# Narrow key tiles placed between wide ones in a causal attention stage

### What does this kernel compute?

```python
attn = jnp.einsum('bhtd,bhsd->bhts', q, k) * hs ** (-0.5)
causal_mask = jnp.arange(T)[None, :] <= rows
...
full_attn = padded_causal.at[:, :, rows, cols_f].set(future_attention)
full_attn = jnp.where(full_mask, full_attn, NEG)
sm = jax.nn.softmax(full_attn, axis=-1)
sm_causal = jnp.where(causal_mask, sm[..., :T], 0.0)
...
causal_x = jnp.einsum('bhts,bhsd->bhtd', sm_causal, v)
new_x = (causal_x + future_x).transpose(0, 2, 1, 3).reshape(B, T, D)
```

### What does the change do?

The units of a half are gone through in another order: wide, narrow, wide, narrow. The product that ends the accumulation of a half is then that of key tile 2 or 4, no longer 3 or 7. The order of the maxima, the steps within a unit and the amount of work are as they were.

```diff
 HALVES, HB = 2, 4
-UNITS = [(half, s) for half in range(HALVES) for s in range(HB * (half + 1))]
+UNITS = [(0, s) for s in (0, 3, 1, 2)] + [(1, s) for s in (0, 7, 1, 6, 2, 5, 3, 4)]
+LAST_KEYS = (2, 4)
...
                     last = nc.tensor.matmul(c.PS[32 * h:32 * h + 32, 6, o:o + w], c.VG[:, g % 2, s, h, :],
                                             c.PT[:, u % 2, h // 2, h % 2, 0:w],
-                                            start=(s == 0), stop=(s == HB * (half + 1) - 1))
+                                            start=(s == 0), stop=(s == LAST_KEYS[half]))
```

### What does the profiler show before the change?

One profiled execution on the slowest core, in us unless ns is written; L12 is line 12 of the kernel. 1 busy time (PEld: TensorE's weight loads), 2 busy tenths in 40 slices (PEclk: granted clock), 3 DMA queues, 4 the chain that ended last, 5 costly groups with the idle time before them and its releaser, 6 DMA issues. The chain is left out here.

```text
span 1749.7 us, 36330 instructions
## 1 busy us (share of the span) xinstructions
PE 1463.4 (84%) x13008; PEld 882.3 (50%) x13008; DVE 1136.4 (65%) x2662; ACT 697.8 (40%) x942; POOL 433.5 (25%) x733
## 2 busy tenths in 40 slices
PE   5786899999999576749999998999985885497797
PEld 3443466666666333313443433444425782397697
DVE  3898455555554478858786876787826765564467
ACT  2221222222222043464565665566572441614414
POOL 1454000000000133341322322322222432606402
PEclk8898799999999888967998999999997896698899
DMA  3100000000000033341111111111003215511203
GB/s 113 44 1 0 1 0 0 0 0 0 0 0 1 14 96 114 126 92 24 33 26 20 33 26 20 30 28 20 2 2 128 91 37 139 113 52 51 50 3 51
DMA packets 91944, 69.24 MB, mean 40 GB/s; under 512 B 50080, under 2 KB 72480, under 8 KB 91552
## 3 DMA queue, kind: packets, MB, share of 16 engines
q1 hardware_dynamic: 90992, 66.75, 15.7%
q10 hardware_dynamic: 816, 0.59, 0.1%
HBM read 43.79 MB, written 23.13 MB: 38 GB/s over the span
## 5 line engine op out<-in xcount | busy, mean ns | idle before, releaser
L1151 DVE TENSOR_REDUCE MP<-PS 128x1 f32<-128x512 f32 (+3 forms) x768 | 383.1, 550 | 117.8 <-PE PS L1293 80.1
L1269 ACT ACTIVATE PT<-PS 128x1024 f32<-128x1024 f32 (+3 forms) x384 | 290.8, 811 | 164.8 <-PE PS L1339 164.1
L1289 PE MATMUL PS<-KS,QS 96*128 96x512 bf16 (+3 forms) x768 | 242.0, 349 | 27.1 <-DMA KS<-qk_parts 21.9
L1339 PE MATMUL PS<-QS,KS 99*128 99x512 bf16 (+3 forms) x768 | 193.0, 336 | 12.9 <-issue 7.9
L1234 POOL TENSOR_SCALAR_AFFINE_SELECT PT<-PT 128x256 f32<-128x256 f32 x256 | 102.0, 406 | 371.7 <-ACT PT L1269 370.0
L680 DVE TENSOR_TENSOR HH<-PS,SG 128x1024 f32<-128x1024 f32 x72 | 88.2, 1225 | 146.6 <-PE PS L774 135.7
L728 ACT ACTIVATE SG<-PS 128x1024 f32<-128x1024 f32 x72 | 72.9, 1023 | 254.8 <-PE PS L768 254.8
L1289 PEld LDWEIGHTS PS<-KS,QS 96*128 96x128 bf16 x768 | 71.5, 99 | 204.1 <-DVE MP L1151 110.1
L1316 PE MATMUL PS<-PT,VG 128*32 128x512 f32 (+3 forms) x1536 | 165.5, 503 | 5.8 <-POOL PT L1234 5.2
L757 PEld LDWEIGHTS PS<-WD,HH 128*128 128x128 f32 x1152 | 138.7, 192 | 30.6 <-issue 30.6
L774 PE MATMUL PS<-HT,WU 128*128 128x512 f32 x288 | 137.3, 599 | 10.7 <-DVE HH L680 10.7
(11 more groups left out here) (286 smaller groups left out, 2434.2 us busy)
## 6 DMA issues: line engine op xcount, KB each, us to landing
future_v<-VF SPq DMA_DIRECT2D x8, 1024.0 KB, 4.4
VF<-future_v SPq DMA_DIRECT2D x8, 1024.0 KB, 6.0
qk_parts<-PARTS SPq DMA_DIRECT2D x24, 256.0 KB, 2.6
QS<-qk_parts SPq DMA_DIRECT2D x96, 64.0 KB
KS<-qk_parts SPq DMA_DIRECT2D x96, 64.0 KB
XR<-ht_mid SPq DMA_DIRECT2D x8, 512.0 KB, 18.8
h<-H SPq DMA_DIRECT2D x8, 256.0 KB, 2.4
H<-h SPq DMA_DIRECT2D x8, 256.0 KB, 2.9
```

The source lines that it names most:

```text
L1151: nc.vector.reduce_max(c.MP[:, t, half, h:h + 1], c.PS[:, max_bank(u), 0:w], X_AXIS).then_inc(max_taken, 1)
L1269: nc.scalar.activation(c.PT[:, u % 2, p, :, 0:w], c.PS[:, 2 * p:2 * p + 2, 0:w], ACT.Exp).then_inc(exp_done, 1)
L1289: last = nc.tensor.matmul(c.PS[:, bank, 0:w], c.QS[0:KM, slot, h, t * P:(t + 1) * P], c.KS[0:KM, slot, h, 512 * half:512 * half + w], star ...
L1339: mm = nc.tensor.matmul(c.PS[:, h, 0:w], c.KS[0:KA, g, h, s * P:(s + 1) * P], c.QS[0:KA, g, h, first:first + w], start=True, stop=True)
```

### What were the times without the change?

| what | value |
|---|---|
| time, median of 3 | 1756.06 us (1754.45 to 1761.74) |
| the profiled execution: its time / its span | 1752.75 / 1749.7 us |
| PE busy | 1463.4 us, 84% |
| DVE / ACT / POOL busy | 1136.4 / 697.8 / 433.5 us |
| the attention stage, first to last value product (L1316) | 810.2 to 1314.3 us |
| PE and DVE busy from 800 to 1320 us | 489.5 and 377.9 us of 520 |

### Did it help?

Run time went up by 1.3%.

The kernel after takes 1774.56 us (median of 4, 1769.45 to 1781.37), the kernel before 1755.26 us beside it. The ratio is 1.0129, 95% interval 1.0094 to 1.0164: it is slower by 1.3%. Its profiled execution took 1773.59 us, with a span of 1771.5 us.

A forecast was written before the change was run, and what follows sets the result against it. The prediction took TensorE to bound the attention stage (busy 489.5 of 520 us). Gains of 10, 4 and 4 us less losses of 10 and 4 us made it 4 us faster: 1752 us, range 1737 to 1770 us.

The forecast's parts named there:

- The wait of 0.20 us before the last product: End of each of 16 groups: a 512-wide last unit's exponential and mask lengthen TensorE's wait by 0.65 us, 10 us slower.
- Spreading the narrow steps: Across each of 16 groups: the ring of three banks absorbs more of the TensorE-VectorE mismatch, 0.6 us each, 10 us faster.
- The prediction's own way to the other side: Narrow steps 5 and 7 beside the widest maxima stall on VectorE: about 1767 us; slower by over 0.5% had chance 0.22.
- Step 10 isn't masked any more: Late in a group: that unit's product no longer waits behind the splitting of the shift on GpSimd, 4 us faster.
- The shift rows get 2 us more to arrive: End of a group: wide last steps give the shift rows some 2 us more before the next group, 4 us faster.
- The large gaps: Gaps of 4.68 us between sequences, expected to stay as they were.
- Smaller losses where the narrow steps meet wide maxima: Within groups, where narrow steps stand beside wide maxima: some 4 us slower.
- Terms of -10, -4 and -4 us: The three predicted gains: spread narrow steps 10 us, unmasked step 10 4 us, more time for the shift rows 4 us.
- the +10 us for the tail: End of each group: the predicted loss from the longer wait before the last product, 10 us over 16 groups.

### Why was the prediction wrong?

The prediction was 1752 us with a range of 1737 to 1770 us; the kernel took 1774.56 us, 19.3 us more than the kernel before beside it (ratio 1.0129).

The main cause is that TensorE waits for the chain of exponential and mask at both ends of a group of four heads. The wait before a group's last product grew from 0.20 to 0.80 us, 9.9 us over the 16 groups, and in ten of the fifteen passages from group to group 0.44 us less of score matmuls saved nothing, 4.4 us: 14.3 of the 19.5 us by which the stage grew. Three measurements bear this out. With the last two units exchanged, so that the last is as wide but needs no mask, the wait before the last product was 0.23 us in place of 0.80 and the kernel took 1767.48 us. With the reductions of VectorE halved in both kernels the new order was still 19.5 us slower (1755.08 against 1735.55 us), so full-width reductions are not what makes it slower. And in the new order with those reductions, leaving out the mask of the first unit and exchanging the last two brought 1755.08 down to 1744.01 us, with the wait at 0.23 us and the passage 0.21 us shorter. That the other half of the passage's loss is the exponentials' is worked out from the recorded waits; no run took them away. With full reductions the missing first mask made the passage only 0.06 us shorter, since there VectorE holds the product nearly as long as the mask does.

Point by point:

- **The wait of 0.20 us before the last product grows to about 0.9 us, 10 us more.** Right in mechanism and size: it was 0.80 us, up to 0.90 in the last four groups, 9.9 us in all.
- **Spreading the narrow steps takes 0.6 us off each group, 10 us.** This is the step that failed. The prediction treated the losses of the old order to VectorE, about 1 us a group, as one sum that mixing would shrink. The old order did lose nearly that: with halved reductions a regular group got 0.77 us shorter. But the new order loses as much, 0.78 us. Over the stage, from first to last product, halving brought the old order 10.2 us and the new one 9.5 us. So of the 10 us from mixing next to nothing came. Where waits went from the steps after the first (0.36 us), others came at steps 3 to 5 and 7 (0.68 us; 0.33 of it is gone with halved reductions), where the narrow units of steps 3, 5 and 7 stand beside maxima of 3 to 4 tiles' width. The prediction's own way to the other side, that the narrow steps beside wide maxima stall on VectorE as the old ones did and only the longer tail is left, about 1767 us, had this right, but not the beginning of a group.
- **What no term held: the beginning of a group.** Step 0 has no product of an earlier unit, so TensorE comes up against the two exponentials of the first unit (1.94 us together) and their mask. In the old order the score matmuls of step 1, 384 columns, ran in part of that time; with 128 columns they leave it empty, 0.45 us. With the first half's order alone changed, the passage of a regular group kept its 5.05 us although 0.44 us of scores had left it.
- **Step 10 isn't masked any more: 4 us.** The interval after step 9 had 0.16 us less of waits in a regular group, but only 0.03 us less with halved reductions in both kernels: nearly all of it was VectorE's. At 0.03 us a group the missing mask is worth about 0.5 us.
- **The shift rows get 2 us more to arrive: 4 us.** Two waits of 0.54 us for that transfer, in the passages into the second and the tenth group, are gone; those two passages were 0.7 us longer than the others before and no longer are, 1.4 us in all. The large gaps lie between sequences, as said, but they didn't stay: the one after the eighth group grew, from 4.68 to 6.42 us.
- **Smaller losses where the narrow steps meet wide maxima: 4 us.** In a regular group the 0.68 us above stand against 0.52 us given back (0.36 us, and 0.16 us after step 9), 0.16 us net.

Terms of -10, -4 and -4 us were thus worth about 0, -0.5 and -1.4, the +10 us for the tail was right, and 4.4 us at the groups' beginnings, 2.2 us in the eighth passage and 2.0 us in the last group were missing. That last group has no maxima beside it, and what it lost in steps 1 to 9 it lost with halved reductions too, so it isn't VectorE's.

Two things stay open. The passage after the eighth group took 11.70, 11.50 and 11.25 us in the three kernels whose second half has the old order, and 13.99 to 14.94 us in the five with the new one; from the kernel before to the kernel after 0.64 us of the growth is the wider last product and 1.74 us a longer stretch without a matmul (6.42 against 4.68 us), and what TensorE waits for there the trace doesn't say. And whether the second half's new order would pay if it ended each group with a narrow unit was not tried.

### What carries over to other kernels?

In a software pipeline of scores, exponential, mask and product, a step's engine times matter in the middle, but at both ends of a group the latency of the chain does: keep the last unit short and, if possible, unmasked, and put wide work after the first unit, since less matmul work in front of a wait saves nothing. Cut a group into intervals between two fixed events and subtract the work that moved: what is left are the waits, and they add up to the change, as long as the granted clock of the intervals compared is the same. Before counting on a better balance of two engines, check step by step which engine each new pair of widths is bound by; an average over the stage gave a gain here that wasn't there.

### What did the runs show of the hardware?

Half the columns did not halve a reduction: 128x512 took 683 ns, 128x256 took 415 ns and 128x128 took 284 ns, so by a straight line an estimated 150 ns are spent whatever the width (2 x 415 - 683 = 147). At the end of a group 0.16 us passed from the last exponential's end to the start of its mask (1174.14 to 1174.30 us) and 0.06 us from the mask's end to the product (1174.71 to 1174.77), so that a mask of 0.41 us between the two cost 0.57 us. After the break between two sequences TensorE ran at its lower clock for a time: in the kernel before the granted clock was 1.00 (2.4 GHz) from 1055 to 1062 us, 0.50 (1.2 GHz) from 1069 to 1072.5 us, after 4.68 us without a matmul, and 1.00 again from 1074 us. The first pair of score matmuls there took 1.03 us, and 0.60 us elsewhere. Which groups began at the lower clock differed from one recorded execution to the next: the first interval of the thirteenth group took 2.22 us in the new order, at a granted clock of 1.00, and 3.83 us with the last two units exchanged, at 0.55, with the same work.
